# The store of the aggregated q is issued from GpSimd's queue instead of SyncE's ring

## The diff under test

The store of the 1 MB `staged[2]` to `q_aggregated` is issued by GpSimd, behind its six side loads of the slot s = 2, and no longer by SyncE behind its core loads of that slot. It waits for the same event (`pw_out`, the fourth relu of the head's q) and signals the same semaphore (`q_stored`). SyncE still waits for all 16 stores at the end of the phase.

```diff
--- before.py
+++ after.py
@@ -770,10 +770,6 @@
                     if not past(h, 1) and s == 1:
                         sp.wait_ge(raw_stored, ALL_STORED)
                     load_core(sp, window[sl], raw_dram, hl, sl, ALL_SETS, core_loaded[sl])
-                if s == 2:
-
-                    sp.wait_ge(pw_out, HEAD_CHUNKS * h + CHUNKS)
-                    sp.dma_start(qa_dram[bass.ds(h, 1), :, :].rearrange("h m t -> (h m) t"), staged[2]).then_inc(q_stored, 16)
 
             for s in range(2):
                 sp.wait_ge(kind_stored[s], 16)
@@ -810,6 +806,9 @@
                         pool.wait_ge(raw_stored, ALL_STORED)
                     for left in (True, False):
                         load_side(pool, window[sl], raw_dram, hl, sl, ALL_SETS, left, SIDES, side_loaded[sl])
+                if s == 2:
+                    pool.wait_ge(pw_out, HEAD_CHUNKS * h + CHUNKS)
+                    pool.dma_start(qa_dram[bass.ds(h, 1), :, :].rearrange("h m t -> (h m) t"), staged[2]).then_inc(q_stored, 16)
                 if s < 2:
 
                     if past(h, 1):
```

## The computation

```python
def reference(x, ...):
    x = _L0_conv_ref(x, ...)      # attention at full resolution, x: (8, 128, 64, 64)
    return _L1_conv_ref(x, ...)

def _L1_conv_ref(x, w_qkv, w_dw, w_pw, w_proj, ...):
    qkv = jnp.einsum('oc,bchw->bohw', w_qkv, x)                  # 384 channels
    dw = jax.lax.conv_general_dilated(qkv, w_dw, window_strides=(1, 1),
         padding=[(2, 2), (2, 2)], dimension_numbers=('NCHW', 'OIHW', 'NCHW'),
         feature_group_count=qkv.shape[1])                       # 5x5 depthwise
    agg = jnp.einsum('goi,bgihw->bgohw', w_pw, dw.reshape(B, G, I, H, W)).reshape(B, G * O, H, W)
    ms = jnp.concatenate([qkv, agg], axis=1)
    att = _relu_linear_att(ms, H, W)                             # relu(q) (relu(k)^T v), by head of 8
    p = jnp.einsum('oc,bchw->bohw', w_proj, att)
    inv = bn_gamma / jnp.sqrt(bn_var + BN_EPS)
    p = p * inv[None, :, None, None] + (bn_beta - bn_mean * inv)[None, :, None, None]
    return x + p
```

## Where the time went without the edit

| | before |
|---|---|
| time, median of 3 (lowest to highest) | 1311.92 us (1310.11 to 1312.9) |
| the profiled execution | 1318.83 us, span 1317.1 us |
| busy share: TensorE, VectorE, ScalarE, GpSimd | 83%, 58%, 40%, 51% |
| granted TensorE clock, mean | 0.923 |
| DMA, all queues | 299.13 MB, 227 GB/s over the span |
| SyncE's ring (q1) | 248.37 MB, 65.2% of 16 engines |
| ScalarE's ring (q10) | 37.06 MB, 11.4% |
| GpSimd's queue (q0) | 13.20 MB, 4.7% |

### One profiled run, no edit

The page is one execution under the profiler, slowest core; times in us unless marked ns, Lnnn a source line. Parts: engine busy times, 40 slices in busy tenths (PEclk is TensorE's granted clock), DMA queues, the critical chain, the costliest instruction groups (busy, mean ns, idle before and its releaser), DMA issues. The chain is left out here.

```text
span 1317.1 us, 43734 instructions
## 1 busy us (share of the span) xinstructions
PE 1089.9 (83%) x15975; PEld 784.4 (60%) x15975; DVE 763.8 (58%) x1497; ACT 529.0 (40%) x975; POOL 677.8 (51%) x872
## 2 busy tenths in 40 slices
PE   5999999999897367777885775968767889999998
PEld 4888888888786244444553443645444556666665
DVE  6887888888686233333442332434333458888887
ACT  4777777777676021111221211212111234444443
POOL 6777777777676432333332323334323016666666
PEclk9999999999899687889997887978879889999999
DMA  3576776777877899999999999999999637676673
GB/s 102 147 220 185 229 216 186 226 220 204 251 224 203 220 249 283 262 269 274 284 275 273 221 295 265 267 273 275 271 277 228 195 112 217 213 208 211 212 211 133
DMA packets 219237, 299.13 MB, mean 227 GB/s; under 512 B 24928, under 2 KB 165248, under 8 KB 206848
## 3 DMA queue, kind: packets, MB, share of 16 engines
q1 hardware_dynamic: 196672, 248.37, 65.2%
q10 hardware_dynamic: 9024, 37.06, 11.4%
q0 software_dynamic: 13504, 13.20, 4.7%
HBM read 197.77 MB, written 100.66 MB: 227 GB/s over the span
## 5 line engine op out<-in xcount | busy, mean ns | idle before, releaser
L878 PE MATMUL ps_dw<-window,bands 128*32 128x256 f32 x3072 | 228.9, 426 | 144.3 <-DMA window<-raw_qkv 127.6
L176 POOL DMA_DIRECT2D window<-raw_qkv x96 | 56.0, 583 | 363.3 <-PE ps_dw L878 347.2
L1317 POOL TENSOR_TENSOR q_scaled_lo<-q_scaled,q_scaled_hi 128x512 fp32r<-128x512 f32 x128 | 161.1, 1280 | 127.6 <-ACT q_scaled_hi L1284 127.6
L878 PEld LDWEIGHTS ps_dw<-window,bands 128*32 128x32 f32 x3072 | 92.6, 119 | 222.8 <-issue 184.9
L607 POOL TENSOR_TENSOR x_lo<-x,x_hi 128x512 fp32r<-128x512 f32 x64 | 102.4, 1600 | 96.8 <-ACT x_hi L559 96.8
L515 DVE COPY raw_stage<-ps_qkv 128x384 f32 (+1 forms) x128 | 109.8, 858 | 63.0 <-PE ps_qkv L428 62.9
L1064 DVE COPY raw_stage<-ps_dw 128x512 f32<-128x512 f32 x128 | 88.0, 688 | 99.2 <-PE ps_dw L878 99.2
L596 POOL TENSOR_TENSOR v<-raw_stage,consts 128x128 f32<-128x128 f32 x256 | 125.4, 531 | 6.7 <-ACT k L522 5.9
L180 POOL DMA_DIRECT2D window<-raw_qkv x188 | 115.3, 614 | 19.4 <-issue 4.4
L1284 ACT CAST q_scaled_hi<-q_scaled 128x512 fp32r<-128x512 f32 x128 | 76.4, 618 | 117.7 <-DVE q_scaled L1342 117.7
L515 ACT COPY raw_stage<-ps_qkv 128x384 f32 (+1 forms) x128 | 115.1, 899 | 7.3 <-PE ps_qkv L428 7.1
(11 more groups left out here) (153 smaller groups left out, 2382.2 us busy)
## 6 DMA issues: line engine op xcount, KB each, us to landing
window<-raw_qkv SPq DMA_DIRECT2D x92, 512.0 KB, 19.0
raw_qkv<-raw_stage SPq DMA_DIRECT2D x45, 1024.0 KB, 6.6
window<-raw_qkv SPq DMA_DIRECT2D x92, 384.0 KB, 21.9
window<-raw_qkv ACTq DMA_DIRECT2D x92, 224.0 KB
x_in<-in_x SPq DMA_DIRECT2D x64, 256.0 KB, 3.2
x_steps<-x SPq DMA_DIRECT2D x64, 256.0 KB, 2.1
q_aggregated<-raw_stage SPq DMA_DIRECT2D x16, 1024.0 KB, 14.7
raw_stage<-q_aggregated SPq DMA_DIRECT2D x64, 256.0 KB, 3.4
```

What stands on the lines that cost most here:

```text
L878: mm = pe.matmul(ps_dw[k % 2][g * QUADRANT:(g + 1) * QUADRANT, c, :], bands[s][:, at:at + QUADRANT], pixels, start=True, stop=True)
L1317: pool.tensor_tensor(qs_lo[:, jb % 4, s, :], qs[:, jb % 2, s, :], qs_hi[:, jb % 4, s, :].bitcast(F32), ALU.subtract).then_inc(qs_lo_done, 1)
```

## Forecast, written ahead of the run

The prediction took the sixteen DMA engines as the middle stage's limit. Of 16 x 3.9 = 62 us of store time changing place, about 3 us would stay as gain, with nothing added for engine time: 1309 us, range 1297 to 1323.

## Measured

The edit cost 1.4% of the run time.

The kernel with the change takes 1326.56 us (median of 4 runs, 1321.75 to 1334.36) against 1311.01 us (4 runs, 1308.88 to 1312.9). The ratio is 1.0144, with a 95% interval of 1.0086 to 1.0202: slower by 1.4%. The two profiled executions lie closer together than the medians (1318.83 and 1321.75 us). From the first to the last convolution matmul of the middle stage they took 611.4 us before (from 441 to 1052 us of the span, so it begins earlier than the 500 us given above) and 616.8 us after, 5.4 us more. One trace of each kernel therefore shows where time is lost; how much is lost comes from the repeated runs.

What follows compares the result with a forecast made beforehand.

Steps and rivals of the forecast that it cites:

- The busy share: Middle stage: the sixteen DMA engines are the limit, busy for 0.99 and 1.03 of two 40 us stretches.
- a fixed rate: Middle stage: DMA at 270 GB/s, so each 1 MB store takes at most 3.9 us, which come back on other loads.
- The sign of the next step: SyncE's ring: without the store, at most 3.9 us less lies ahead of the core load, the one landing last.
- rings a little more even: DMA rings, middle stage: of 62 us that change place, about 3 us stay as gain, an estimate.
- The side loads: GpSimd's queue: the store delays a side load about 3.9 us, inside about 8 us before it becomes the last.
- the rival: GpSimd's queue: side loads land after the core load, each head waits about 0.8 us longer, 1325 us; slower had chance 0.28.
- Engine time: SyncE and GpSimd: neither held longer; one more issue on GpSimd, about 0.6 us a head, stands in idle time.

## Afterwards

### Why the prediction was wrong

The prediction was 1309 us, slightly faster, within 1297 to 1323 us. The change measured 1326.56 us against 1311.01 us, ratio 1.0144 (1.0086 to 1.0202).

**The main cause.** It is when the 1 MB of a head's q store is served. In SyncE's ring it stood behind the core loads (the four largest DMAs) of the next head's k window, the input of TensorE's k group; in GpSimd's queue it is served beside them. The last of those core loads then lands 29.6 us after issue instead of 26.8 us. TensorE's k group started right behind that landing, 0.2 us, in 12 of 13 heads instead of 4. The gap ahead of the k group grows from 1.1 to 4.3 us, and 2.0 us of that come back ahead of the q and v groups. In the two traces a head takes 39.05 us instead of 38.13 us, the mean of uneven heads (31.9 to 43.1 us before), and the whole middle stage 5.4 us more; the repeated runs put the loss at 15.6 us between the medians. So the traces show the place of the loss and not its whole size. That the moment is the cause is shown by a copy of 1 MB from an idle tile, put at that moment into a kernel without the store: it took 1.0145 times the time before. On the same GpSimd queue, with the store one slot later behind the side loads, the kernel took 0.998 of the time before.

**The busy share was read rightly, what it means was not.** The prediction took the DMA engines as saturated in the middle stage, and they are busy throughout: a share of 1.02 to 1.03 in the stretches after the change, and 1.01 over 400 us with the store or without. From that it made a fixed rate, 1 MB at 270 GB/s, 3.9 us for each store. This term failed. With the sixteen stores left out the kernel took 0.9958 of the time before, which is 5.5 us in all, 0.34 us a store instead of 3.9 us; at its dearest place, in the change, a store costs about 1.5 us, an estimate from the ratios 1.0144 and 0.9958. Busy engines moved 98.1 MB of loads in 400 us with no store, 96.8 and 98.1 MB beside the store in SyncE's ring (two traces, the second with a small DMA added), 93.9 MB beside it after the change, and again 98.1 MB with the store on GpSimd a slot later. So the bytes per busy us are no constant: here they fell with nothing changed but the store's place.

**The sign of the next step failed with it, and with it the forecast of a faster kernel.** The prediction counted the store as 3.9 us that lie ahead of a core load and go away with the change. That is the order of issue for the v core loads, behind the store, and yet the last of these too landed later, 27.5 us after issue instead of 25.5 us. It passed over the k core loads, issued on average 15 us before the store, which the ring had kept ahead of it and which were still landing: of the store's sixteen landings 5.2 came before their last one, and 15.9 after the change. The "rings a little more even", with 3 us of gain, did come about (SyncE's ring fell from 65.2% to 61.9% of the engines' time), but no gain from it shows in any time.

**The side loads were judged rightly, and the rival was not the one that came.** The prediction gave the side loads about 8 us of slack behind the core loads, and said that they stay inside. After the change the last of them landed after 19.4, 17.5 and 18.8 us in the q, k and v windows, the last core load after 28.9, 29.6 and 27.5 us. The stated way to a slower kernel, side loads landing last behind the store and 1325 us in all, gave about the measured time for a reason that did not occur.

**Engine time was judged rightly.** One more DMA of 128 rows on GpSimd, a small one, at the same point gave a ratio of 1.0012 (0.9974 to 1.0051). The software queue is not the main reason either: on ScalarE's hardware ring the same store gave 1.0101 (1.0059 to 1.0144). The Trainium skill, page "DMA: Bandwidth & Descriptors", section "Issuing engines are not separate DMA queues", says that DMAs of all issuing engines run on the same 16 DMA engines and interleave, and that issuing from several of them saves only issue time. The trace agrees that there was no bandwidth to win (107.34 MB moved in 400 us before and 104.40 MB after). The Trainium skill, on the same page, "DMA: Bandwidth & Descriptors", section "Queues, rings and completion order", says that each DMA engine takes turns between the rings that have work. The landing of the store, 16.2 us after issue in SyncE's ring and 10.7 us in GpSimd's queue, agrees with a store that no longer waits its place in line.

**What stays open.** That all sixteen engines serve the store before the k window is complete doesn't set the price alone. A copy issued together with the k core loads, also wholly ahead of their last landing, cost about 1% over no store, and a copy a slot later about as much; at the change's moment it was 1.9%. A theory that the price lies in the few us without edge loads in flight forecast that the early copy is nearly free, and fell. With two of the four k core loads issued behind the store, all in SyncE's ring, the kernel took 1.006 (1.0027 to 1.0093), so the order within one ring has a price too; but those two loads were also issued later. Nor is the landing of the k window alone the price: without any store it came after 27.8 us, later than the 26.8 us before, and the kernel was a little faster, as the gap ahead of v was 6.4 us instead of 9.1 us. Why the delay of the k window isn't wholly given back to the windows behind it was not settled. That the DMA engines drift apart when the store is in a second queue was tested only as the whole cause; it may hold a share of the rest.

### What to carry to other kernels

A store that moves to another queue leaves its place in line, and in a stage bound by DMA that place is what to ask about: list the loads that were issued before it and are still landing, and see which of them an engine waits for. Price a transfer among busy DMA engines by leaving it out, not by its bytes over the mean rate. If a store must share the engines with loads that are waited for, try it later, behind loads with slack: here a slot later cost nothing that the runs can tell (0.998, 0.9949 to 1.001), though another engine then waited 7.59 us for it.

### What the runs showed of the hardware that was not expected

- With DMA shares of 1.01 or 1.02 in all kernels, the mean rate of 600 to 1000 us ranged from 245 GB/s (loads only) over 261 GB/s (the change) to 272 GB/s (the store a slot later, behind the side loads).
- The sixteen landings of one DMA, one for each DMA engine, spread differently from kernel to kernel. Of the 128 KB loads of the filter bands on SyncE's ring, the last landing came 0.2 to 0.6 us behind the fifteenth with the store in that ring, and 2.2 to 4.3 us behind it after the change (means of the q, k and v groups; 1.3 to 2.5 us with the store on ScalarE's ring, 0.7 to 1.1 us with no store). It goes neither with the queue nor with the price: with the store on GpSimd a slot later, ahead of the side loads, it was 0.3 to 0.8 us, and with a copy of 1 MB at that place, 2.2 to 4.1 us, at nearly the same ratio (1.0052, the store 1.0032). Which engine lags the records don't tell.
- A wait can change its name without changing its cause: TensorE's wait put down to the window loads fell from 86.5 to 67.2 us while the kernel became slower, and the difference stood under "issue".
